# Denominators of two linear attentions as extra columns of their numerators' matmuls, and VectorE operations rewritten as scalar_tensor_tensor

**Profiler page.** How to read it: one execution, slowest core, us unless ns; L and a number is a source line. 1 busy time by engine, 2 the same in 40 slices (tenths; PEclk the granted TensorE clock), 3 DMA queues, 4 the chain that set the end, 5 groups by cost and what they waited for, 6 DMA issues and landing times.

```text
span 362.2 us, 6820 instructions
## 1 busy us (share of the span) xinstructions
PE 343.3 (95%) x2429; PEld 306.5 (85%) x2429; DVE 232.1 (64%) x436; ACT 193.9 (54%) x456; POOL 196.1 (54%) x172
## 2 busy tenths in 40 slices
PE   8999999999999899989878999989999999799996
PEld 8889898679888699978767699969999898799884
DVE  3999987734485612488898881355448757879700
ACT  4999548637993222273066991258156752457300
POOL 4899266125897330116136997069056970659910
PEclk9999999989999999999999999999999999899999
DMA  7970240029967250000039966145223660312000
GB/s 241 339 243 1 49 134 2 0 66 294 381 204 171 51 118 0 2 0 2 0 107 307 345 194 197 48 148 162 71 67 116 200 213 20 111 49 76 1 29 29
DMA packets 24403, 43.33 MB, mean 120 GB/s; under 512 B 3634, under 2 KB 3634, under 8 KB 24370
## 3 DMA queue, kind: packets, MB, share of 16 engines
q1 hardware_dynamic: 24082, 42.85, 37.9%
q10 hardware_dynamic: 288, 0.05, 0.1%
HBM read 42.37 MB, written 0.52 MB: 118 GB/s over the span
## 4 chain that ended last, share of the span: by engine, by line
PE 83%; DVE 9%; ACT 2%; issue 2%; DMA 1%; POOL 1%; SPq 1%; POOLq 0%; DVEq 0%
PE bank L542 15%; PE bank L529 10%; PE bank L549 7%; PE bank L533 5%; PE bank L824 4%; PE bank L836 4%; PE bank L514 4%; PE bank L838 3%; PE bank L803 3%; PE bank L692 3%; PE bank L520 2%; PE bank L519 2%; PE bank L518 2%; PE bank L715 2%; PE bank L609 2%
## 5 line engine op out<-in xcount | busy, mean ns | idle before, releaser
L1936 POOL TENSOR_TENSOR wl<-wraw,wh 128x512 fp32r<-128x512 f32 x123 | 166.0, 1350 | 71.1 <-ACT wh L1644 62.4
L1644 ACT CAST wh<-wraw 128x512 fp32r<-128x512 f32 (+1 forms) x136 | 78.3, 626 | 16.0 <-PE bank L533 5.2
L542 PE MATMUL bank<-XT,wh 128*128 128x256 f32 x208 | 52.2, 289 | 1.2 <-POOL wl L1936 1.2
L542 PE MATMUL bank<-XT,wl 128*128 128x256 f32 x208 | 51.3, 284 | 0.0
L542 PEld LDWEIGHTS bank<-XT,wh 128*128 128x128 f32 x208 | 40.2, 193 | 1.7 <-issue 1.0
L542 PEld LDWEIGHTS bank<-XT,wl 128*128 128x128 f32 x208 | 40.2, 193 | 0.0
L1926 POOL TENSOR_TENSOR rstd<-ve,half 128x1 f32<-128x1 f32 x14 | 8.5, 608 | 52.8 <-DVE ve L1101 52.7
L1720 ACT ACTIVATE PR<-bank,nmax 128x256 f32<-128x256 f32 (+1 forms) x64 | 29.4, 475 | 3.1 <-DVE nmax L1260 2.8
L1267 DVE COPY PT<-bank 128x512 f32<-128x512 f32 (+1 forms) x32 | 20.2, 650 | 16.3 <-PE bank L824 16.3
L549 PE MATMUL bank<-XT,wh 128*128 128x256 f32 x208 | 28.8, 283 | 0.0
L549 PEld LDWEIGHTS bank<-XT,wh 128*128 128x128 f32 x208 | 26.6, 191 | 0.0
(11 more groups left out here) (295 smaller groups left out, 784.3 us busy)
## 6 DMA issues: line engine op xcount, KB each, us to landing
wraw<-in_weights SPq DMA_DIRECT2D x88, 256.0 KB, 3.6
wraw<-in_sp_w SPq DMA_DIRECT2D x22, 256.0 KB, 4.5
wraw<-in_ffn_w SPq DMA_DIRECT2D x20, 256.0 KB, 5.8
wraw<-in_tm_w SPq DMA_DIRECT2D x16, 256.0 KB, 6.5
rslot<-in_rows SPq DMA_DIRECT2D x9, 256.0 KB, 6.7
X<-in_x SPq DMA_DIRECT2D x2, 256.0 KB, 3.2
router_w<-in_routers SPq DMA_DIRECT2D x1, 512.0 KB
out<-ZN SPq DMA_DIRECT2D x2, 256.0 KB, 2.0
```

The costliest lines, as they stand in the source:

```text
L542: mm(ps[:, f * N:(f + 1) * N], part[:, token(2 * (j % 2) + f)], src[0][:, c, :], start=begin, stop=False, skip_group_check=True)
L1644: s.copy(parts(k)[0], raw(k, choice)).then_inc(high_done, 1)
L1936: g.tensor_tensor(lo, raw(k, choice), hi.bitcast(F32), ALU.subtract).then_inc(low_done[0], 1)
```

**Starting point.**

| | before |
|---|---|
| median of 3 runs | 365.28 us (364.56 to 366.42) |
| the profiled execution's own time | 363.99 us |
| its span in the trace | 362.2 us |
| granted TensorE clock, mean | 0.99 of full speed |
| PE busy | 343.3 us (95%) |
| DVE busy | 232.1 us (64%) |
| ACT busy | 193.9 us (54%) |
| POOL busy | 196.1 us (54%) |
| chain that ended last, by engine | PE 83%; DVE 9%; ACT 2%; issue 2%; DMA 1%; POOL 1% |

**Computes.**

```python
# layer 0, "mix": linear attention
phi(t) = elu(t) + 1                      # q = phi(x @ Wq + bq), k = phi(x @ Wk + bk), v = x @ Wv + bv
# layer 1, "per": Performer attention
phi(v) = max(exp(-0.5 * |v|^2), eps) * exp(min(v @ omega, 50))
# both, per head:
kv  = k.T @ v                            # 64 x 64
ks  = k.sum(axis=0)                      # 64
out = (q @ kv) / (q @ ks)                # numerator / denominator
# around them: a graph convolution (degree-normalised adjacency from 4096 edges), softmax
# attentions (ffn, sp, tm, cr), a routed choice of weights, layer norms, and an MLP (up, GELU, down)
```

**Modification.**

- The key sums go into two more columns of `KV` (130 columns for each pair of heads in place of 128), and `KS` is gone. One numerator matmul then gives its pair's two denominators as well. Two pairs fit one bank, so each attention's products take four banks (`num.0` to `num.3`, one for half of a token tile) in place of three, and 8 matmuls in place of 16.
- For each of the four banks VectorE takes a reciprocal of 4 columns, waits for it, and multiplies 256 columns.
- VectorE operations on SBUF operands (`tensor_tensor`, `tensor_copy`, `tensor_scalar`) become `scalar_tensor_tensor`, with a neutral scalar or the same tile as second tensor. The weighted one-hot tables read the edge weight as a tensor broadcast over 256 columns.
- VectorE builds the one-hot tables of group 6 ahead of the copies out of the key-value sums; those of groups 7 and 5 stay behind them.

```diff
-        + both("per.kv") + ["per.den"] + both("per.num", "per.oT", "per_o")
+        + both("per.kv") + by_half("per.num") + both("per.oT", "per_o")
...
-        KV = sb("KV", [P, HP, P])
-        KS = sb("KS", [P, HP, 2])
+        KV = sb("KV", [P, HP, P + 2])
... linear_products
-                ps = take(f"{name}.den")
-                for t in range(NT):
-                    for p in range(HP):
-                        at = t * H + 2 * p
-                        last = mm(ps[:, at:at + 2], qphi[:, p, token(t)], KS[:, p, :], start=True, stop=True)
-                last.then_inc(full_of(f"{name}.den"), 1)
-                for t in range(NT):
-                    ps = take(f"{name}.num.{t}")
-                    for p in range(HP):
-                        last = mm(ps[:, token(p)], qphi[:, p, token(t)], KV[:, p, :], start=True, stop=True)
-                    last.then_inc(full_of(f"{name}.num.{t}"), 1)
+                for n in range(2 * NT):
+                    t, i = divmod(n, 2)
+                    ps = take(f"{name}.num.{n}")
+                    for k in range(2):
+                        p = 2 * i + k
+                        last = mm(ps[:, k * (P + 2):(k + 1) * (P + 2)], qphi[:, p, token(t)], KV[:, p, :], start=True,
+                                  stop=True)
+                    last.then_inc(full_of(f"{name}.num.{n}"), 1)
... VectorE
+            def minus(dst, whole, high):
+
+                return v.scalar_tensor_tensor(dst, whole, 1.0, high.bitcast(F32), ALU.mult, ALU.subtract)
... weighted_hots
-                        last = v.tensor_scalar(h[:, c, 2 + i, :], iota16[:, :], edge_f[:, 1, e:e + 1],
-                                               ewr[:, i, e:e + 1].bitcast(F32), ALU.is_equal, ALU.mult)
+                        last = v.scalar_tensor_tensor(h[:, c, 2 + i, :], iota16[:, :], edge_f[:, 1, e:e + 1],
+                                                      ewr[:, i, e:e + 1].bitcast(F32).broadcast_to([P, N]),
+                                                      ALU.is_equal, ALU.mult)
... weight_low; query_low and low_of likewise
-                        v.tensor_tensor(lo, raw(k), hi.bitcast(F32), ALU.subtract).then_inc(low_done[1], 1)
+                        minus(lo, raw(k), hi).then_inc(low_done[1], 1)
... elu_in
-                v.tensor_scalar(PT[:, u, :], PR[:, u, :], 0.0, None, ALU.min).then_inc(phi_in, 1)
+                v.scalar_tensor_tensor(PT[:, u, :], PR[:, u, :], 0.0, PR[:, u, :], ALU.min, ALU.min).then_inc(phi_in, 1)
... diagonals
-                        v.tensor_copy(KS[s, pairs, b], sums[s, :, P])
+                        v.tensor_copy(KV[s, pairs, P + b], sums[s, :, P])
... linear_out
-                filled(dve, f"{name}.den")
-                v.reciprocal(den[:, :, :].rearrange("p t h -> p (t h)"), bank(f"{name}.den")[:, 0:NT * H])\
-                    .then_inc(read_of(f"{name}.den"), 1)
-                stored(dve, f"{name}.den")
-                for t in range(NT):
-                    job = f"{name}.num.{t}"
+                for n in range(2 * NT):
+                    t, i = divmod(n, 2)
+                    job = f"{name}.num.{n}"
                     filled(dve, job)
-                    v.tensor_tensor(by_head(O[:, t, :]), by_head(bank(job)[:, :]),
-                                    den[:, t, :].unsqueeze(2).broadcast_to([P, H, 64]), ALU.mult)\
-                        .then_inc(read_of(job), 1)
+                    sums = bank(job)[:, 0:2 * (P + 2)].rearrange("p (k n) -> p k n", k=2)
+                    inverse = den[:, t, 4 * i:4 * i + 4].rearrange("p (k b) -> p k b", k=2)
+                    link(v.reciprocal(inverse, sums[:, :, P:P + 2]))
+                    v.tensor_tensor(O[:, t, i * N:(i + 1) * N].rearrange("p (k b d) -> p k b d", k=2, b=2),
+                                    sums[:, :, 0:P].rearrange("p k (b d) -> p k b d", b=2),
+                                    inverse.unsqueeze(3).broadcast_to([P, 2, 2, 64]), ALU.mult).then_inc(read_of(job), 1)
... VectorE's program around "mix"
             weighted_hots(4)
+            plain_hots(6)
             dve.wait_ge(consts, ALL_CONSTS)
             diagonals("mix")
-            for g in PLAIN_ORDER[1:]:
+            for g in (7, 5):
                 plain_hots(g)
             linear_out("mix")
... the MLP
-                link(v.tensor_tensor(X[:, :, :], X[:, :, :], other, ALU.add))
+                link(v.scalar_tensor_tensor(X[:, :, :], X[:, :, :], 1.0, other, ALU.mult, ALU.add))
             for j in range(FC // 2):
                 stored(dve, f"up.{j}")
-                link(v.tensor_copy(chunks(G[0], j), gf[j % 4]))
-                v.tensor_tensor(chunks(G[1], j), gf[j % 4], chunks(G[0], j).bitcast(F32), ALU.subtract)\
-                    .then_inc(split_low, 1)
+                link(v.scalar_tensor_tensor(chunks(G[0], j), gf[j % 4], 1.0, gf[j % 4], ALU.mult, ALU.max))
+                minus(chunks(G[1], j), gf[j % 4], chunks(G[0], j)).then_inc(split_low, 1)
```

More of the change, by code:

```diff
@@ L100, in both, with by_half @@
     return [f"{n}.{t}" for n in names for t in range(2)]
+def by_half(name):
+    return [f"{name}.{n}" for n in range(2 * NT)]
 def attention_jobs(a):
@@ L110, in attention_jobs @@
     return out
-JOBS = (["gateT"] + both("xT0", "mix_v", "mix_k", "mix_q", "gnn") + both("mix.kv") + ["mix.den"]
-        + both("mix.num", "mix.oT") + ["cntT"] + both("mix_p", "adj")
+JOBS = (["gateT"] + both("xT0", "mix_v", "mix_k", "mix_q", "gnn") + both("mix.kv")
+        + by_half("mix.num") + both("mix.oT") + ["cntT"] + both("mix_p", "adj")
         + both("xT1") + ["r0.hid", "r0.out"] + both("ffn_q", "ffn_k") + ["attT", "ffn_v.0"]
@@ L135 @@
             "down": "down.1"}
-FIRST_CONSTS, IOTA_CONST, ALL_CONSTS = 3, 4, 16
+FIRST_CONSTS, IOTA_CONST, ALL_CONSTS = 3, 4, 15
 CANDIDATES, FETCHED = {"ffn_q": K0, "sp_q": K1}, 2
@@ L758, in heads_to_features @@
                     else:
-                        stored(pe, f"{name}.num.{t}")
+                        for i in range(2):
+                            stored(pe, f"{name}.num.{2 * t + i}")
                     for c in range(DC):
@@ L1294, in query_low @@
                 dve.wait_ge(q_high, 2 * SPLIT_SCORES.index(name) + j + 1)
-                v.tensor_tensor(chunks(QR[1], j), chunks(Q, j), chunks(QR[0], j).bitcast(F32), ALU.subtract)\
-                    .then_inc(q_low, 1)
+                minus(chunks(QR[1], j), chunks(Q, j), chunks(QR[0], j)).then_inc(q_low, 1)
             def key_low(name, j, bias):
@@ L1319, in low_of @@
                 dve.wait_ge(split_high, high)
-                return v.tensor_tensor(chunks(pair[1], j), whole, chunks(pair[0], j).bitcast(F32), ALU.subtract)
+                return minus(chunks(pair[1], j), whole, chunks(pair[0], j))
             dve.wait_ge(edges_loaded, 32)
@@ L1599, in _ @@
             for t in range(NT):
-                last = v.tensor_tensor(XN[:, t, :], XN[:, t, :], row_there("cr_o"), ALU.add)
+                last = v.scalar_tensor_tensor(XN[:, t, :], XN[:, t, :], 1.0, row_there("cr_o"), ALU.mult, ALU.add)
             link(last)
@@ L1973, in _ @@
             make(g.memset(KV[:, :, :], 0.0))
-            make(g.memset(KS[:, :, :], 0.0))
             make(g.memset(omega[:, :, :], 0.0))
```

**Effect.** Slower: a run takes 1.1% more time than it did.

| | before | after |
|---|---|---|
| median | 365.15 us (363.24 to 366.42, 11 runs) | 369.93 us (367.24 to 370.7, 11 runs) |
| ratio after / before | | 1.0107 (95%: 1.0083 to 1.0131) |
| profiled execution, its span | 363.99 us, 362.2 us | 369.93 us, 368.1 us |
| PE busy | 343.3 us | 341.8 us |
| DVE busy | 232.1 us | 242.4 us |

The change made the kernel slower, by about 3.9 us (365.15 x 0.0107; 3.0 to 4.8 by the interval). TensorE is busy 1.5 us less, VectorE 10 us more, and VectorE's share of the chain has doubled.

What follows compares the result with a forecast made beforehand. The prediction took TensorE to bound the kernel (busy 95% of the span). Its terms, -1.3 us in "mix", -0.4 in "per" and about -0.4 at low parts, gave 363.2 us, range 360.0 to 365.6.

Steps and rivals of the forecast that it cites:

- the new denominators gain time: Both linear attentions: dropping 16 key-sum matmul passes for more VectorE work gains 1.3 us in "mix", 0.4 in "per".
- the four pairs: Each attention's four VectorE reciprocals and half-size multiplies: about 2.6 us with the waits between them.
- the rewritten operations are neutral: VectorE's rewritten SBUF operations: no cost, since the new form seems to wait for GpSimd just as the old does.
- the 0.4 us that I had added for gains at low parts: Where VectorE's low parts of weights feed the chain: small gains, about -0.4 us in the sum.
- My route to a slower kernel: VectorE casts and weighted tables grow, collide more with GpSimd, delayed low parts stall TensorE: 367.3 us, chance 0.10 of slower.

**Why the prediction was wrong.**

**The main cause of the measured outcome.** The change made the kernel about 1.1% slower because VectorE's one-hot tables of the edges, ahead of the first linear attention's products, ran into four GpSimd instructions, which subtract a weight's high part from the weight to get its low part. The eight operations of one weighted table group took 7.3 us in place of 3.8. TensorE waited 4.2 us for them and then ran 4.6 us at a mean granted clock of 0.63 in place of 1.00. With GpSimd's four subtractions replaced by fills that read nothing (so that weight's low part was left out), and all of the change kept, the wait went, the clock stayed at 1.00, and the kernel took 363.5 us, 0.55% less than before (0.26 to 0.84%), where the change as it stands takes 1.07% more.

**That the new denominators gain time: right.** I had put the two attentions at 1.3 and 0.4 us, 1.7 in all. With the four banks alone, every operation in its old form and order, the kernel was 0.66% (0.36 to 0.95%) faster than before, about 2.4 us (1.3 to 3.5). In the second attention, from the start of the last feature map to the last transposes, the chain took 6.37 us before and 5.75 us after: 0.6 us. The sizes held (reciprocal 0.175 us where 0.16 was estimated, multiply 0.42 where 0.41 was); the four pairs took 2.3 us where I had 2.6.

**That the rewritten operations are neutral: the step that failed.** I put their cost at nothing, from one pair of rows: a scalar_tensor_tensor beside GpSimd took 1.60 us and a tensor_tensor 1.75. Measured, with the four banks in place and the tables in their old order, the rewriting took the kernel from 363.25 to 368.31 us, 5.1 us. For the size of those rows the reading was right; after the change the low part in the new form took 1.76 us in the same place. (So no run shows the 0.4 us that I had added for gains at low parts.) But "no shorter beside GpSimd" isn't "neutral". The weighted tables follow each other 0.39 us apart in the new form where the old one was 0.32 apart, and an elu minimum takes 0.69 us in place of 0.43 when GpSimd is idle. Such steps, and two low parts that now met GpSimd (2.69 us in place of 1.30), brought VectorE to the last weighted group at 45.0 us in place of 43.3. There the kernel before had 1.4 us to spare, and GpSimd's subtractions begin at about 45 us. Four of the eight table operations each waited one of them out and took about 1.5 us in place of 0.47. So 1.7 us of lateness became 5.2 us.

**The moved tables: left out of the sum.** The prediction never priced the step that puts the plain tables of group 6 ahead of the copies out of the key-value sums. With the products and this move alone, and no rewritten operation, the kernel was no faster than before (ratio 1.0014, 0.9977 to 1.005), against 0.9934 without the move: the moved table also met GpSimd (3.9 us in place of 1.65), TensorE waited 2.2 us for the copies, and the gain was gone.

**How the loss divides.** Beside the four banks alone (ratio 0.9934), the move alone adds 0.8%, the rewriting alone 1.4% (ratio 1.0073, 1.0045 to 1.0101), and both together 1.7% (1.0107). The two overlap, and the rewriting is the larger. With the weighted tables back in their old form, and the rest of the change kept, the kernel was still 0.33% slower than before (0.03 to 0.64%). The weighted tables in the new form, put alone into the kernel before, cost nothing that can be told (ratio 1.0013, 0.998 to 1.0045): there VectorE arrived at 44.2 us, a microsecond ahead of GpSimd. A wait that held GpSimd back until the weighted group was done gained nothing either (ratio 1.0124, 1.0046 to 1.0202), since the collision moved to the plain group 6.

**My route to a slower kernel** had casts and weighted tables grow, collide more with GpSimd and delay low parts that TensorE waits for, at 367.3 us and one chance in ten. It named the right agents, but TensorE waited for the tables themselves and not for low parts, and the loss of clock behind that wait wasn't in it. The trace before held what was needed: 1.4 us between the end of the weighted tables and their use, and GpSimd's subtractions that began while the group's seventh operation ran and lengthened its eighth to 1.52 us.

**Not settled.** How much each smaller rewritten operation (elu minimum, low parts) adds to the lateness was not tried one by one. Outside this collision the whole rewriting can cost little: with GpSimd's reads gone the changed kernel was as fast as the products alone, within the intervals (0.9945 and 0.9934).

**What to carry to other kernels.**

Price a rewritten instruction at its rate when the neighbour is idle as well as beside it, and then ask how much time its engine has to spare before the next engine needs the result. Look up what another engine starts just behind that point: a small delay that slides a run of short operations under a neighbour's long ones can be multiplied (here 1.7 us became 5.2), and a wait of TensorE can then cost again in clock (here 1.5 us). When a change also reorders work, price the reorder as a term of its own.

**What the runs showed of the hardware.**

Short VectorE operations beside GpSimd reads can take GpSimd's pace: 128x256 tables that follow each other 0.39 us apart alone took about 1.5 us each, four in a row, beside GpSimd subtractions of some 1.4 us, and kept their 0.39 us beside GpSimd fills of 0.53 us. The Trainium skill, "SBUF — State Buffer", section "Who interferes with whom", says that a VectorE instruction with two SBUF inputs contends with a GpSimd instruction that reads SBUF and not with one that only writes; the fills agree (eight operations in 3.25 us, against 7.31 beside reads).

The old form, with a single tensor input and two per-partition scalars, waited too: the last operation of the last weighted group took 1.52 us in the kernel before, where the others took 0.40.

A start ahead of GpSimd doesn't settle who waits. In the kernel before with only the weighted tables rewritten, VectorE started 1.0 us ahead of GpSimd's low parts (44.15 against 45.16) and all eight operations ran through at their own pace, while GpSimd's four took 7.55 us in place of 5.74. In the changed kernel with the tables in their old form it also started 1.0 us ahead (44.74 against 45.74), and the last four operations took about 1.4 us each in place of 0.40. Whether the form makes that difference isn't shown; it is one profiled execution of each.

After waits of 2.2 to 4.5 us TensorE ran at its lower level of 1.2 GHz for some microseconds: the granted clock of 52.4 to 57.0 us was 0.63 behind the 4.2 us wait of the changed kernel, that of 53.5 to 60.0 us was 0.74 behind the 2.2 us wait with the products and the move alone, and it was 1.00 from 48.2 to 57.0 us in the run with fills, which had no such wait.
